# Moving table loads, weight splits, routing and the last adds of a four-block layer chain to other places and engines

**Trace summary.** How to read it: one execution, slowest core, us unless ns; L and a number is a source line. 1 busy time by engine, 2 the same in 40 slices (tenths; PEclk the granted TensorE clock), 3 DMA queues, 4 the chain that set the end, 5 groups by cost and what they waited for, 6 DMA issues and landing times.

```text
span 154.8 us, 3052 instructions
## 1 busy us (share of the span) xinstructions
PE 117.2 (76%) x986; PEld 88.0 (57%) x986; DVE 93.9 (61%) x356; ACT 68.6 (44%) x153; POOL 76.2 (49%) x112
## 2 busy tenths in 40 slices
PE   0498779898629765869839999799999998968700
PEld 0277769887529462423312445699989986624400
DVE  3750065598627769984763003887888785166992
ACT  3009551477861582935210353556465555005420
POOL 8101019888614348677773000157787877400460
PEclk9999999999965999977995599999999999999955
DMA  2998999999960001101111399011010111181013
GB/s 45 344 317 321 407 397 402 405 337 296 122 98 0 0 0 37 34 17 52 56 52 34 72 185 138 5 53 37 35 55 34 54 52 38 51 236 35 0 34 102
DMA packets 20864, 19.31 MB, mean 125 GB/s; under 512 B 11313, under 2 KB 17618, under 8 KB 20850
## 3 DMA queue, kind: packets, MB, share of 16 engines
q1 hardware_dynamic: 14130, 13.60, 30.8%
q0 software_dynamic: 1632, 4.11, 7.9%
q10 hardware_dynamic: 5088, 1.43, 4.1%
HBM read 12.99 MB, written 4.63 MB: 114 GB/s over the span
## 4 chain that ended last, share of the span: by engine, by line
PE 34%; DVE 28%; issue 10%; DMA 9%; ACT 8%; POOL 7%; SPq 2%; DVEq 1%; POOLq 0%
PE bank L642 32%; DVE sb_tX L1254 5%; DVE sb_hlo L1259 5%; DMA sb_gb<-in_layer_rows 4%; ACT sb_w_high L528 4%; DVE sb_stats L1037 2%; DMA sb_gb<-returned 2%; POOL sb_rstd L344 2%; DMA returned<-sb_w,sb_page_ends 1%; POOL sb_tX L380 1%; DMA sb_idx_raw<-in_itok_B 1%; DVE sb_mv L1040 1%; DVE sb_idx_t L974 1%; POOL paged L387 1%; ACT sb_hTs L514 1%
## 5 line engine op out<-in xcount | busy, mean ns | idle before, releaser
L446 POOL DMA_INDIRECT returned<-sb_w,sb_page_ends x23 | 26.1, 1134 | 24.6 <-ACT sb_w L599 19.1
L1254 DVE SCALAR_TENSOR_TENSOR sb_tX<-bank,sb_side 128x512 f32<-128x512 f32 x23 | 15.9, 691 | 15.9 <-PE bank L642 15.4
L344 POOL TENSOR_TENSOR sb_rstd<-sb_veps,sb_minus_half 128x2 f32<-128x2 f32 x16 | 11.4, 710 | 25.6 <-DVE sb_veps L1044 25.5
L593 ACT ACTIVATE sb_hhi<-sb_tX 128x512 f16<-128x512 f32 x23 | 14.5, 631 | 15.4 <-DVE sb_tX L1254 15.3
L642 PE MATMUL bank<-sb_wraw,sb_ident_split 128*128 128x512 f32 x32 | 20.3, 723 | 0.0
L642 PE MATMUL bank<-sb_w_high,sb_hhi 128*128 x92 | 16.8, 221 | 3.1 <-DVE sb_hlo L1259 3.1
L642 PE MATMUL bank<-sb_page_room,sb_w_high 128*128 128x128 f16 x184 | 17.7, 219 | 0.3 <-ACT sb_w_low L566 0.3
L566 ACT ACTIVATE sb_w_low<-bank 128x512 f16<-128x512 f32 x16 | 9.4, 594 | 18.5 <-PE bank L642 18.5
L403 POOL DMA_INDIRECT paged<-sb_rows,sb_slots x14 | 13.9, 993 | 5.5 <-issue 3.6
L642 PE MATMUL bank<-sb_w_low,sb_hhi 128*128 x92 | 16.6, 219 | 0.0
L642 PE MATMUL bank<-sb_w_high,sb_hlo 128*128 x92 | 16.6, 220 | 0.0
(11 more groups left out here) (185 smaller groups left out, 255.2 us busy)
## 6 DMA issues: line engine op xcount, KB each, us to landing
sb_w<-in_layer_weights SPq DMA_DIRECT2D x8, 514.0 KB, 6.0
sb_wraw<-in_expert_weights SPq DMA_DIRECT2D x8, 512.0 KB, 11.1
sb_gb<-in_layer_rows SPq DMA_DIRECT2D x8, 192.0 KB, 6.4
paged<-sb_page_room POOLq DMA_DIRECT2D x1, 1495.0 KB, 17.1
sb_x_tok<-in_x SPq DMA_DIRECT2D x4, 128.0 KB, 4.5
sb_gb<-returned SPq DMA_DIRECT2D x2, 256.0 KB, 4.1
sb_gb<-returned ACTq DMA_DIRECT2D x2, 256.0 KB, 4.5
out<-sb_f SPq DMA_DIRECT2D x4, 128.0 KB, 1.9
```

The source lines that it names most:

```text
L344: g.tensor_tensor(rstd[:, which, two], veps[:, which, two], minus_half[:, :], ALU.pow).then_inc(S(f"rstd{which}"), 1)
L446: g.indirect_dma_start(returned, bass.IndirectOffsetOnAxis(ap=page_ends[:, j, 0:1], axis=0), yrow[:, j, :], None).then_inc(S("returned"), 16)
L593: a.activation(hhi[:, j % DEEP, :, :], hid[:, j % DEEP, :, :], ACT.Relu).then_inc(S("hhi"), 1)
L1254: done(v.scalar_tensor_tensor(hid[:, j % DEEP, :, :], up_ps[j % DEEP][:, :].rearrange("p (c n) -> p c n", c=C), 1.0 / SPLIT, bias.unsqueez ...
```

**Timings so far.**

| what | value |
|---|---|
| time, median of 3 runs | 156.85 us (156.59 to 157.05) |
| the profiled execution's own time | 156.62 us |
| its span on the core | 154.8 us |
| PE busy | 117.2 us (76%) |
| DVE busy | 93.9 us (61%) |
| ACT busy | 68.6 us (44%) |
| POOL busy | 76.2 us (49%) |
| expert weight load, 8 of 512 KB, issue to landing | 11.1 us (median) |
| `paged` filled with blanks, 1495 KB, issue to landing | 17.1 us |

**Task.**

```python
# block 0: the feed-forward layer that idx0[b] picks, then a layer norm
h = gelu(x @ Wi[idx0] + bi[idx0])                  # 128 -> 512
r = h @ Wo[idx0] + bo[idx0] + x
f = norm(r) * gamma[idx0] + beta[idx0]
# block 1: one step of a 2D drift and diffusion equation on the 128x128 plane
f = maximum(f + dt[b] * (-grad(A * f) + 0.5 * grad2(B * f)), 0)
# block 2: norms, a style from a small net, then the top 2 of 8 experts of each token
h = norm(norm(f) * ln_g + ln_b, over tokens) * (softplus(gamma_b) + 1e-8) + beta_b
gates, idx = top2(softmax(h @ router))
f = f + sum_k gates[k] * (relu(h @ w1[idx[k]] + b1[idx[k]]) @ w2[idx[k]] + b2[idx[k]])
# block 3: an adapter 128 -> 32 -> 32 -> 128 with the batch's expert, then a layer norm
hidden = gelu(f @ down_W.T + down_b)
f = norm((hidden @ We[idx3].T + be[idx3] + emb[idx3]) @ up_W.T + up_b + f) * ln_gamma + ln_beta
```

**Change tried.**

- Stage 0: ACT loads gelu's table first; `softplus` (tables of exp and ln) and a reload of gelu's follow the gelus of pair 0. PE multiplies `ones16` by itself 38 times ahead of x and 3 times behind each turned pair.
- POOL sets the blanks after `gam_abs`, and SP, not POOL, issues their store, behind the expert weights. The late constants come right behind the first bias.
- ACT splits weights 0 to 3 at the head of stage 1, 4 in stage 2, 5 to 7 at the end of stage 3 (before: three in stage 1, three in stage 2 and two in stage 3, each behind `block1_mixed`).
- Pair 0's routing moves from the middle of stage 3 to its end and into the drain, and the low halves are spread otherwise through the drain.
- Tail: PE adds the residual `x1` in PSUM; DVE adds only the two returned rows (`both`), and the norm reads PSUM. The 24 products of `stay_awake` give way to products of `x1`, those of pairs 1 to 3 done twice.

```diff
-HIGH_AT = {1: (0, 1, 2), 2: (3, 4, 5), 3: (6, 7)}
+HIGH_AT = {1: (0, 1, 2, 3), 2: (4,), 3: (5, 6, 7)}
 DEEP = 3
...
         yk = gb[:, :, :, :].rearrange("p b k n -> p (b k n)")[:, 0:2 * B * P].rearrange("p (b k n) -> p b k n", k=2, n=P)
-        x2, x2T, z3, xhat = x_tok, xT, f, x1
+        both, x2T, z3, xhat = x_tok, xT, f, x_tok
         adapt, h3 = (w0_flat[0:A3 + 1, (PAGES + i * B) * P:(PAGES + (i + 1) * B) * P].rearrange("a (b n) -> a b n", n=P) for i in range(2))
...
                 sp.dma_start(wraw[:, c, :, :], d["expert_weights"][c, :, :, :]).then_inc(S(f"w2_in{c}"), 16)
+            sp.wait_ge(S("blank"), 3)
+            sp.dma_start(paged.rearrange("(j p) w -> p j w", p=P), blank[:, :, :]).then_inc(S("paged"), 16)
             sp.wait_ge(S("idx2"), 1)
...
             g.memset(off[:, 0, :], 0.0).then_inc(S("small"), 1)
-            g.memset(blank[:, :, 0:P], 0).then_inc(S("blank"), 1)
-            g.memset(blank[:, :, P + 1], 0).then_inc(S("blank"), 1)
-            g.iota(blank[:, :, P], [[P, PAGES]], base=YROWS, channel_multiplier=1).then_inc(S("blank"), 1)
             def reciprocal_root(which, n, k):
...
             pool.wait_ge(S("small"), 9)
+            pool.wait_ge(S("gam_abs"), 1)
+            g.memset(blank[:, :, 0:P], 0).then_inc(S("blank"), 1)
+            g.memset(blank[:, :, P + 1], 0).then_inc(S("blank"), 1)
+            g.iota(blank[:, :, P], [[P, PAGES]], base=YROWS, channel_multiplier=1).then_inc(S("blank"), 1)
             def products(n):
...
             def late_constants():
-                pool.wait_ge(S("blank"), 3)
-                pool.dma_start(paged.rearrange("(j p) w -> p j w", p=P), blank[:, :, :]).then_inc(S("paged"), 16)
+                pool.wait_ge(S("ident_in"), 16)
                 g.tensor_scalar(ident_split[:, :], ident, SPLIT, None, ALU.mult).then_inc(S("idents"), 1)
...
                     with_bias(0)
+                    late_constants()
                 if n0 is not None:
...
                     style_affine(n2)
-                if s == 0:
-                    late_constants()
             def scatter_second(n):
...
                 a.activation(warm[:, :], ones8[0:1, 0:1], function).then_inc(S("warm"), 1)
-            load_table(ACT.Exp)
+            load_table(ACT.Gelu)
             act.dma_start(cst[:, P:4 * P], d["constants"][:, P:4 * P]).then_inc(S("cst_in"), 16)
...
                 if s == 0:
-                    softplus()
                     act.wait_ge(S("warm"), 1)
-                    load_table(ACT.Gelu)
-                    act.wait_ge(S("warm"), 2)
                     block0_gelu(0)
                     block0_gelu(1)
-                if nr is not None:
-                    row_high(nr)
-                    gates(nr)
+                    softplus()
+                    load_table(ACT.Gelu)
+                if s == 1:
+                    for c in HIGH_AT[1]:
+                        split_high(c)
                 if n2 is not None:
...
                     block0_gelu(2 * s + 3)
-                if n0 is not None:
+                if s < NP - 1:
                     block1_mixed(n0)
-                for c in HIGH_AT.get(s, ()):
-                    split_high(c)
                 if n1 is not None:
                     block2_norm(n1)
+                if s == 2:
+                    for c in HIGH_AT[2]:
+                        split_high(c)
                 if n2 is not None:
                     block2_style(n2)
+            row_high(0)
+            gates(0)
+            for c in HIGH_AT[3][:1]:
+                split_high(c)
+            block1_mixed(3)
+            for c in HIGH_AT[3][1:]:
+                split_high(c)
             def split_low(first, last):
...
             block2_scale(2)
-            split_low(0, 1)
+            split_low(0, 2)
             row_high(1)
...
             block2_norm(3)
-            split_low(1, 3)
+            split_low(2, 4)
             block2_scale(3)
             row_high(2)
-            split_low(3, 4)
+            split_low(4, 5)
             gates(2)
             block2_style(3)
-            split_low(4, 6)
+            split_low(5, 8)
             row_high(3)
-            split_low(6, 7)
+            split_low(8, 9)
             gates(3)
-            split_low(7, 4 * C)
+            split_low(9, 4 * C)
             act.wait_ge(S("scattered"), 16 * 2 * B)
...
                 act.wait_ge(S("h3_ps"), g + 1)
-                a.activation(h3[0:A3, 2 * g:2 * g + 2, :], pair(4 + g)[0:A3], ACT.Gelu, bias=db[:, 0:1]).then_inc(S("h3"), 1)
+                a.activation(h3[0:A3, 2 * g:2 * g + 2, :], pair(g, 1)[0:A3], ACT.Gelu, bias=db[:, 0:1]).then_inc(S("h3"), 1)
             def tail_norm(g):
...
                 for b in (2 * g, 2 * g + 1):
-                    ins = a.activation(xhat[:, b, :], r[:, b, :], ACT.Identity, bias=r3_b[:, b:b + 1], scale=rstd[:, 3, b:b + 1])
+                    ins = a.activation(xhat[:, b, :], pair(4 + g)[:, b % 2, :], ACT.Identity, bias=r3_b[:, b:b + 1], scale=rstd[:, 3, b:b + 1])
                 ins.then_inc(S("xhat"), 1)
...
                 mm(tot_ps[n], ones16[:, :], before[:, 2 * n + 2, :]).then_inc(S("place_ps"), 1)
+            def stay_early(times):
+                for _ in range(times):
+                    mm(bank[0][:, 0:P], ones16[:, :], ones16[:, :])
             for s, n0, n1, n2, nr in stages():
                 if s == 0:
+                    pe.wait_ge(S("small"), 9)
+                    stay_early(38)
                     pe.wait_ge(S("ident_in"), 16)
...
                         style(k)
+                        stay_early(3)
                     style(NP)
...
                     block0_down(2 * n0 + 1)
-                if nr is not None:
-                    route_logits(nr)
                 if n1 is not None:
...
                 if nr is not None:
-                    route_places(nr)
+                    block1_turn(3)
+                    route_logits(nr)
                 if s + 1 < NP:
...
                        ).then_inc(S("low_ps"), 1)
-            block1_turn(3)
+            low_halves(0, 1)
             block1_mixed(3)
-            low_halves(0, 1)
+            low_halves(1, 2)
+            block1_step(3)
+            route_places(0)
             block2_turn(2)
-            block1_step(3)
             route_logits(1)
-            low_halves(1, 2)
+            low_halves(2, 3)
             route_places(1)
-            low_halves(2, 3)
+            low_halves(3, 4)
             block2_turn(3)
             route_logits(2)
-            low_halves(3, 4)
+            low_halves(4, 5)
             route_places(2)
-            low_halves(4, 6)
+            low_halves(5, 7)
             route_logits(3)
-            low_halves(6, 7)
+            low_halves(7, 8)
             route_places(3)
             adapter_parts()
-            low_halves(7, 9)
+            low_halves(8, 9)
             pe.wait_ge(S("cnt"), 1)
             mm(page_ps, cnt[:, 0:1], ident).then_inc(S("page_ps"), 1)
+            low_halves(9, 11)
             def output_bias():
...
                 t.transpose(bank[4][0:B * E2, 0:P], share[:, 2, :, :].rearrange("p b e -> p (b e)"), ident).then_inc(S("share_ps"), 1)
+                low_halves(11, 12)
                 pe.wait_ge(S("shareT"), 1)
...
             output_bias()
-            low_halves(9, 4 * C)
+            low_halves(12, 4 * C)
             stay_awake(3, bank[3])
...
             page_steps(step)
-            stay_awake(10, bank[1])
             adapter()
-            stay_awake(14, bank[1])
+            def first_part_turned(n, closed):
+                for b in range(2):
+                    mm(pair(n)[:, b, :], x1[:, 2 * n + b, :], ident, start=b == 0, stop=closed and b == 1)
+            def first_part(n, closed):
+                mm(pair(4 + n).rearrange("p b n -> p (b n)"), ident, x1[:, 2 * n:2 * n + 2, :].rearrange("p b n -> p (b n)"), stop=closed)
+            pe.wait_ge(S("y"), PAGES)
+            for n in (1, 2, 3):
+                first_part_turned(n, True)
+                first_part(n - 1, True)
+            pe.wait_ge(S("adapt"), 1)
+            first_part_turned(0, False)
+            first_part(0, False)
+            for n in (1, 2, 3):
+                first_part_turned(n, False)
+                first_part(n, False)
             def block3_turn(n):
-                pe.wait_ge(S("x2"), n + 1)
-                if n == 0:
-                    pe.wait_ge(S("adapt"), 1)
+                pe.wait_ge(S("both"), n + 1)
                 for b in range(2):
-                    ins = t.transpose(pair(n)[:, b, :], x2[:, 2 * n + b, :], ident)
+                    ins = mm(pair(n)[:, b, :], both[:, 2 * n + b, :], ident, start=False, stop=b == 1)
                 ins.then_inc(S("x2T_ps"), 1)
+            def block3_straight(n):
+                mm(pair(4 + n).rearrange("p b n -> p (b n)"), ident, both[:, 2 * n:2 * n + 2, :].rearrange("p b n -> p (b n)"),
+                   start=False, stop=False)
```

(49 more changed lines are left out.)

**Effect.** New time over old: 1.0306, so slower.

| what | before | after |
|---|---|---|
| time, median of 4 runs | 156.72 us (155.56 to 157.05) | 161.08 us (160.36 to 162.72) |
| ratio to before | | 1.0306, 95% interval 1.0205 to 1.0408 |
| the profiled execution's own time | 156.62 us | 162.72 us |
| its span | 154.8 us | 160.9 us |

The profiled execution after is the longest of its four runs, so the traces differ by 6.1 us where the medians differ by 4.4. PE is busy for 123.0 us (117.2 before), DVE for 90.5 (93.9), ACT 69.5 (68.6), POOL 74.5 (76.2).

The account below looks back on a forecast made before the run. Bounds: the pairs' serial passage through stages 0 to 3, PE's low halves until the first page, DVE in the tail. Gains of 0.5 + 5 + 1 + 1.7 = 8.2 us gave 148.6 us, range 145.0 to 152.8.

Parts of the forecast that it names:

- The opening: Before stage 1: products of ones bring PE's fast form forward, gelu skips the last table load; pair 0 gains 3 to 5 us.
- The wait for the weights: Head of stage 1: ACT waits for the fourth expert weight, perhaps until about 30 us; at most 1 us of gain left.
- Stages 2 and 3: Fewer splits on ACT ahead of norm and style, about 2 us; pair 0's routing moved later, 3 us; together 5.
- The start of the drain: After stage 3: the drain starts about 5 us earlier.
- The drain itself: Low halves ahead of the first page: three move into earlier gaps, scatters keep a floor; adds 1 us of gain.
- The tail: After the pages: DVE adds fall out, 2.1 us, less about 0.4 for PSUM reads and more PE work; gain 1.7.
- The slow side: Stage 1: weights land late, ACT stands until about 35 us, PE idle and slow, tail slows too; 158.5 us, slower 0.04.

**Why the prediction was wrong.**

It said 148.6 us, faster by 5%; the kernel took 161.08, slower by 3.1% (ratio 1.0306, interval 1.0205 to 1.0408). **Main cause: two pieces of ACT's in-order program were put ahead of work that PE waits for, and each made PE stand for 5 to 7 us and then run at about half speed.** PE is the matrix engine, ACT the scalar engine. The four weight splits at the head of stage 1 wait for DMA and hold pair 2's gelus until 31.83 us; the copy `block1_mixed(3)`, 0.37 us long, stands behind five other jobs until 56.76 us. With the splits alone put behind `block1_mixed(1)` the kernel took 155.66 us, with the copy alone at its old place 155.70, with both 151.81, where the kernel before took 155.29 on the same chip (ratios 1.006, 1.0027 and 0.9794, against 1.0306). So both together are 5.1% of the kernel before's time, more than the whole loss of 3.1%.

- **The opening** was to bring pair 0 forward by 3 to 5 us. It did: 5.45 us at its norm, with the first sixteen products in 2.21 us instead of 3.78.
- **The wait for the weights** was foreseen, and its date too ("about 30 us"; the fourth split started at 30.87). The step that failed is its price. The prediction let it eat the gain and leave 0 to 1 us; in fact pair 2's sum came 4.4 us later than before (37.81 against 33.41). Two terms were missing: pair 2's gelus themselves started 2.8 us later than before (31.83 against 29.03), and PE, idle for 7.02 us, came back at a granted clock of 0.55 between 33 and 40 us, the lower of its two levels (1.2 against 2.4 GHz) for nearly all of it. From its first product to pair 2's sum it took 4.71 us; with the opening of the kernel before, PE idled only 2.38 us ahead of the same products, stayed at a clock of 1.00, and took 2.58. The Trainium skill ("TensorE: Matmul & The Clock Gate", Part 1) states that the throttled clock is the default and that activity releases it; by that rule the longer of two idle times is the likelier to leave the clock low, and these two traces agree (7.02 us and 0.55, 2.38 us and 1.00). So the opening bought nothing here: without it the changed kernel took 160.2 us, at a ratio of 1.0234 (1.014 to 1.0327) against 1.0306 (1.0205 to 1.0408).
- **Stages 2 and 3** were to give 5 us, by fewer splits and a later routing of pair 0. From pair 2's sum to pair 3's norm it took 10.1 us instead of 14.4: 4.3 gained in this trace, near what was said, and 3.0 with both stalls removed. It only paid back the stall.
- **The start of the drain** was to come 5 us earlier. This step failed by a wait that the prediction put at nothing. It read past a line of the diff: `block1_mixed(3)` leaves its place and goes behind pair 2's norm, pair 1's style, the rows, the gates and a split. PE waited 4.98 us for it and then did 23 products in 4.67 us at the slow rate. From pair 3's norm to the logits of pair 1 it took 14.3 us instead of 10.3; with the copy at its old place and the splits behind, 8.7.
- **The drain itself** was to give 1 us, and this step failed too. From the logits of pair 1 to the first page it took 37.5 us instead of 36.3, and 38.2 to 39.6 in the five other traces with the new order, against 34.7 in the one other trace with the old order (the kernel before with the new tail). With both stalls removed it took 39.6, so of what the stages won about 3 us were gone again at the first page. One wait in it can be named: the slots of pair 3 come 8.6 us behind its logits (4.8 before), since ACT's gates of pair 3 stand behind a low half that PE makes only after the adapter's parts, and DVE waits 2.83 us for them. The order of the drain was not tried by itself, so its price stays open. The prediction also read the 13.69 us ahead of the first page as low halves only; they begin with 2.90 us of the output bias, in the timeline of the kernel before:

```profile
80.52 2.90 PE L642 MATMUL bank<-sb_b,sb_shareT 64*128 64x512 f32 x4 [1.61 <-DVE sb_shareT L1244]
```

- **The tail** was to give 1.7 us. The adds on DVE (the vector engine) do fall away, but their work became PE's, and PE became what the tail waits for. The new tail alone on the kernel before measured 1.0027 (0.9976 to 1.0077): no gain. The prediction priced the removed adds (0.43 and 0.42 us) and only 0.4 us in all for the products put in their place, which are 0.70 us for each pair beside turns that grew from 0.44 to 0.61.
- **The slow side** was named in kind: ACT standing at the head of stage 1, PE idle and slow, 158.5 us. Its condition, weights that land at 35 us, did not come about; the stall came with the weights on time. The chance of 4% was far too low, since the prediction itself had the weights at about 30 us and the pairs ahead of them 3 to 5 us earlier, so a longer idle time of PE was to be had from its own numbers.

The pieces, from the two traces: 0.1 us at pair 3's norm, 4.0 to the logits of pair 1, 1.1 to the first page, 0 in the page loop, 0.9 in the tail: 6.1 us. The pieces of about 1 us are not sure by themselves: the trace of the kernel before and that of the same kernel with the new tail alone, equal in code up to the tail, lie 1.4 us apart at pair 0's norm and 3.0 at the first page.

**What to carry to other kernels.**

When work on an in-order engine moves, list what now stands behind it and which engine waits for that: here a 0.37 us copy cost 2.8% of the kernel before's time by its place alone, and filler work that waits for a DMA belongs behind what other engines wait for. Work brought forward ahead of a fixed arrival gained nothing here, as PE then idled longer and came back slow (1.0306 with it, 1.0234 without, the intervals overlapping). An add taken from DVE and given to PE as products is saved only if PE has room between its own products there.

**What the runs showed of the hardware beyond that.**

- PE came back slow after idling 7.02 us (clock 0.55 in the next 7 us) and 4.98 us (four products in 1.06 us), and fast after 2.38 us (eight in 1.13 us). The idle time just ahead does not decide it alone: in the kernel before PE came back slow at 67.30 us after idling only 1.85 us (granted clock 0.58 in the next 4.1 us), and fast at 62.00 after 1.98 (1.00 in the next 3.3).
- Turning two 128x128 f32 blocks took 0.44 us as transposes and 0.61 us as ordinary products with the identity, four instructions instead of two in the trace; so adding up in PSUM while turning costs 0.17 us a pair more than the turn alone.
- With the 1495 KB store of the blanks issued by SP, the eight small loads behind it took SP 22.07 us to issue (7.98 before). Nothing on the path waited for them here.
